# A ring of seven decay slots across PSUM and SBUF, one buffer for the input planes, and new instruction lists for every engine

## The chip, the cores and the metric

One Trainium2 chip, one of its cores. The metric is the device time of one execution in microseconds (us), the median of several runs.

## The reference

Eight colour images of 256 x 256 go through three stages. The first makes the tokens: the grey image, convolved with two Scharr filters, h = (|gx| + |gy|) / 2; a row of the picture is a token of 256 values. The second is a Mamba block with ternary weights (sign of W, scaled) and activations rounded to 8 bits; the third is a low-rank feed-forward. Cut to what matters:

```python
h = edges(x)                                     # [8, 256 tokens, 256]
xi, z = split(bitlinear(layernorm(h), W_in))     # 512 channels each
xs = silu(causal_conv4(xi) + conv_b)
dt, Bm, Cm = split(bitlinear(xs, W_x))           # 64, 16, 16
delta = softplus(bitlinear(dt, W_dt))            # [tokens, 512]
deltaA = exp(delta[..., None] * A)               # the decay, 16 states
BX = delta[..., None] * Bm[:, :, None, :] * xs[..., None]
hs[t] = deltaA[t] * hs[t - 1] + BX[t]            # for each channel and state
y = sum_n(hs * Cm) + D * xs
h = h + bitlinear(silu(z) * y, W_out)
h = h + gelu(layernorm(h) @ U1 @ V1 + b1) @ U2 @ V2 + b2
```

## The kernel before

All eight images run on one core, one behind the other and overlapped. Channels lie on the 128 partitions, so 512 channels are four tiles, and 256 tokens lie along the free dimension. An image has 16 states. For each state n the work on the scan goes through five engines:

1. ScalarE makes the decay (`decay`, line 726): for each half of the channels (two tiles, 512 values per partition, `HALF`) two exponentials of `delta * A[:, n]`. It writes them to slot `q % BANKS` of `dA`, three banks of PSUM; q counts the half-states over all images. Column 0 of each tile stays zero (`rings` sets it once), so that the scan starts anew at each tile. Before it writes, it waits until scan `q - BANKS` is done.
2. B times dx (`b_times_dx`) makes BX, 128 x 1024, one buffer of `BX` in a ring of four. Seven states (`VECTOR_STATES`: 0 to 3, 8 to 10) are made on VectorE, from B broadcast in a PSUM bank `Y` by TensorE (`b_row`). Nine (`POOL_STATES`: 4 to 7, 11 to 15) are made on GpSimd (line 356) from `Bb`, B in SBUF, which a DMA broadcasts to all partitions.
3. VectorE scans (`scan`, line 1294): one `tensor_tensor_scan` of 128 x 512 for each half, from a decay slot and half of a BX, into `hs`, a ring of four in SBUF.
4. GpSimd multiplies `hs` by C in place (`c_times_h`, line 367), 128 x 1024, with `Cb` broadcast in SBUF by DMAs, in four groups of four states.
5. TensorE transposes `hs` and adds it into `y_ps` (`add_state`), two banks of PSUM.

GpSimd has one more job per image, `dx = xs * delta` (line 344). It cannot read PSUM. The other stages of the neighbouring images lie between: image p + 1 goes through grey, edges, quantisation, projection, convolution, softplus while image p is scanned, and image p - 1 through gate, output projection and the feed-forward. They share the PSUM banks `Xa`, `Xb` and `Y`.

Input planes come to `ximg`, two buffers (`i % 2`), each 128 x 2 x 3 x 256, and the rows on either side of the middle to `xhalo`, also two. The DMAs are all issued by SyncE (SP), in a fixed order: `load_colours`, `load_halo`, `rows_out` (B and C to DRAM), `b_rows` and `c_rows` (back, broadcast), `store`.

What sets the order is written out by hand for each engine: a `prologue`, a `phase(p)` for p = 0 to 6 and an `epilogue`, each a list of calls. Every call waits for semaphores and then issues its instructions; an engine goes through its list in that order only, so a call that waits holds all that stand behind it. Waits are written as `wait(engine, name, i, count)`: until image i has counted up to `count`.

The decay and the scan, before:

```python
wait(act, "scan", 0, q - BANKS + 1)
for e in range(2):
    et = 2 * half + e
    last = act.activation(dA[:, q % BANKS, e * TOK + 1:(e + 1) * TOK], delta[:, i % 2, et, 1:],
                          ACT.Exp, scale=A[:, et, n:n + 1])
last.then_inc(S["decay"], 1)
...
wait(dve, "decay", 0, q + 1)
dve.tensor_tensor_scan(hs[:, g % RING, part], dA[:, q % BANKS, :], BX[:, g % RING, part], 0.0,
                       ALU.mult, ALU.add).then_inc(S["scan"], 1)
```

ScalarE's functions sit in table sets; `preload_act_table_set` in its list loads one (`natural_log_exp`, `silu`, `gelu`).

Of the kernel before, what the change touches and what calls it, by code (L numbers as in the profile page):

```python
# [26 lines left out]
BANKS = 3  # L27
ROUND = 1.5 * 2.0 ** 23
# [42 lines left out]
def vit_tower_kernel(nc, x, scharr, W_in, conv_w, conv_b, W_x, W_dt, A_log, D, W_out,  # L71
                     U1, V1, b1, U2, V2, b2, out):
    with ExitStack() as ctx:
# [49 lines left out]
        ximg = sb("ximg", [P, 2, LT, COLOURS, DIM])  # L123
        xhalo = sb("xhalo", [96, 2, 2, DIM])
# [30 lines left out]
        Cb = sb("Cb", [P, STATES, TOK])  # L155
        BX = sb("BX", [P, RING, UNIT])
# [25 lines left out]
        X = (Xa, Xb)  # L182
        tail = (Y, Xa)
# [10 lines left out]
        def _(sp):  # L194
            @of_image
            def load_colours(i):
                wait(sp, "gray_ps", i - 2, 1)
                for r in range(LT):
                    sp.dma_start(ximg[:, i % 2, r, :, :], x[i, :, r * P:(r + 1) * P, :].rearrange("c q w -> q c w")
                                 ).then_inc(S[f"x_in{i % 2}"], 16)  # L200

            @of_image
            def load_halo(i):

                wait(sp, "edges_ps", i - 2, 2)
                if i == 0:
                    sp.wait_ge(S["zeroed"], 1)
                for dj in range(3):
                    lo, hi = max(0, 1 - dj), min(DIM, DIM + 1 - dj)
                    sp.dma_start(xhalo[dj:dj + 65:32, i % 2, :, lo:hi],  # L210
# [111 lines left out]
        def _(pool):  # L322
# [52 lines left out]
            def phase(p):  # L375
                c_times_h(p, 0)
                c_times_h(p, 1)
                b_times_dx(p, 4)
                c_times_h(p, 2)
                b_times_dx(p, 5)  # L380
                c_times_h(p, 3)
                b_times_dx(p, 6)
# [3 lines left out]
                c_times_h(p, 6)  # L386
                b_times_dx(p, 11)
                c_times_h(p, 7)
                c_times_h(p, 8)
                b_times_dx(p, 12)  # L390
                c_times_h(p, 9)
                c_times_h(p, 10)
                c_times_h(p, 11)
                b_times_dx(p, 13)
                b_times_dx(p, 14)
                c_times_h(p, 12)
                b_times_dx(p, 15)
# [5 lines left out]
            def epilogue():  # L403
                c_times_h(7, 0)
                c_times_h(7, 1)
                c_times_h(7, 2)
                b_times_dx(7, 4)
                b_times_dx(7, 5)
                c_times_h(7, 3)
                c_times_h(7, 4)  # L410
                b_times_dx(7, 6)
                b_times_dx(7, 7)
                c_times_h(7, 5)
                c_times_h(7, 6)
                b_times_dx(7, 11)
                c_times_h(7, 7)
                b_times_dx(7, 12)
                c_times_h(7, 8)
# [3 lines left out]
                b_times_dx(7, 13)  # L422
# [14 lines left out]
        def _(act):  # L437
# [278 lines left out]
            def decay(i, n, half):  # L716
# [13 lines left out]
            def prologue():  # L730
# [16 lines left out]
                weight_abs(1)  # L747
                weight_abs(2)
# [18 lines left out]
                weight_copy(1)  # L767
# [5 lines left out]
                softplus_ln(0, 1)  # L773
                decay(0, 0, 0)
                gray(1)
# [4 lines left out]
                abs_edge(1, 0)  # L780

            def phase(p):
                decay(p, 2, 1)
                decay(p, 3, 0)
                abs_edge(p + 1, 1)
# [1184 lines left out]
```

## Time and profile before

| | |
|---|---|
| three runs, median (lowest, highest) | 620.84 us (614.63, 623.12) |
| the profiled execution, its own time | 622.32 us |
| its span, first to last instruction | 620.5 us |
| granted clock of TensorE, mean (share of 2.4 GHz) | 0.879 |
| instructions | 8569 |
| moved by DMA | 38.18 MB, 17.5% of 16 engines on the main queue |

The span has three parts: a prologue up to the first scan, a loop in which one image after another is scanned, and a tail in which the last image leaves. In the loop several engines run beside each other, each in its own order. The engine to find is the one that is hardly ever idle there, and then the waits that make up its idle time. Busy time of GpSimd and VectorE counts an instruction from its start to its end, with whatever slows it inside. In the rows, POOL is GpSimd, DVE is VectorE, ACT is ScalarE, PE is TensorE and PEld its weight loads.

### The profile page before, as it was taken

Reading aid. Unit: us, or ns where it says so; the run is one execution under the profiler, and the core shown is the slowest. Engines: PE = TensorE matmul, PEld = TensorE weight load, DVE = VectorE, ACT = ScalarE, POOL = GpSimd, SP = SyncE. Lnnn points to the kernel's source line nnn. Section 1 sums busy time; section 2 is a strip of 40 time slices with the busy share of each in tenths; the row PEclk is TensorE's granted clock in tenths of the full one; section 3 lists DMA queues with packets and bytes.
Section 4 is the critical chain, followed back from the end, with each engine's and each line's share of the span. In section 5 each row is a group of like instructions: output and inputs, shape, how many; then the busy total and the mean of one; then the engine's idle time right before and its main releaser. Section 6 shows DMA issues by size and latency. Waiting matters only on the chain. (4 is left out here: it accounts for less than half of the span.)

```text
span 620.5 us, 8569 instructions
## 1 busy us (share of the span) xinstructions
PE 503.5 (81%) x2856; PEld 412.7 (67%) x2856; DVE 504.6 (81%) x866; ACT 465.0 (75%) x1050; POOL 495.9 (80%) x234
## 2 busy tenths in 40 slices
PE   5777884988798979977997989897988796657867
PEld 4554773777677866876677767785777665545747
DVE  7424989799989997999799997999799978885630
ACT  1754788778987897789887887789968977576461
POOL 5201799998899889888998898988998898999800
PEclk9785998699899987999899978997999878785856
DMA  6006400610015000700062003500160004200001
GB/s 180 0 2 204 154 1 1 205 62 1 1 67 217 1 1 3 254 27 2 1 199 86 1 2 104 180 1 1 38 196 2 1 1 146 86 1 1 1 0 35
DMA packets 21871, 38.18 MB, mean 62 GB/s; under 512 B 5609, under 2 KB 15242, under 8 KB 21827
## 3 DMA queue, kind: packets, MB, share of 16 engines
q1 hardware_dynamic: 19875, 35.73, 17.5%
q10 hardware_dynamic: 1952, 1.90, 1.0%
q8 instruction: 23, 0.38, 0.2%
q14 instruction: 21, 0.17, 0.1%
HBM read 35.27 MB, written 2.36 MB: 61 GB/s over the span
## 5 line engine op out<-in xcount | busy, mean ns | idle before, releaser
L367 POOL TENSOR_TENSOR hs<-hs,Cb 128x1024 f32<-128x1024 f32 x128 | 298.9, 2360 | 22.5 <-DVE hs L1294 22.4
L1294 DVE TENSOR_TENSOR_SCAN hs<-dA,BX 128x512 f32<-128x512 f32 x256 | 296.7, 1207 | 21.7 <-issue 11.7
L726 ACT ACTIVATE dA<-delta,A 128x255 f32<-128x255 f32 x512 | 214.6, 464 | 32.9 <-DVE hs L1294 31.3
L356 POOL TENSOR_TENSOR BX<-dx,Bb 128x1024 f32<-128x1024 f32 x72 | 169.0, 2358 | 14.5 <-DVE hs L1294 14.5
L1462 PE MATMUL y_ps<-eye_c,hs 128*128 128x128 f32 x1024 | 141.8, 292 | 13.7 <-POOL hs L367 13.7
L1462 PEld LDWEIGHTS y_ps<-eye_c,hs 128*128 128x128 f32 x1024 | 127.1, 152 | 25.7 <-POOL hs L367 16.4
L1278 DVE TENSOR_TENSOR BX<-dx,Y 128x1024 f32<-128x1024 f32 x56 | 67.0, 1210 | 6.9 <-issue 2.5
L344 POOL TENSOR_TENSOR dx<-xs,delta 128x1024 f32<-128x1024 f32 x8 | 18.8, 2349 | 49.4 <-DVE delta L1173 49.3
L1462 PE MATMUL Y<-eye_c,bc 128*128 128x128 f32 x112 | 20.6, 306 | 27.8 <-DVE BX L1278 17.0
L1462 PEld LDWEIGHTS Y<-eye_c,bc 128*128 128x128 f32 x112 | 14.1, 152 | 34.2 <-issue 33.4
L1507 PE MATMUL Xb<-ximg,grey_i 128*128 128x256 f32 x96 | 28.4, 456 | 8.6 <-DMA ximg<-in_x_dram 5.3
L1649 PE MATMUL y_ps<-D_i,xs 128*128 128x128 f32 x128 | 18.0, 299 | 18.8 <-DVE u L1182 18.8
L1507 PEld LDWEIGHTS Xb<-ximg,grey_i 128*128 128x128 f32 x96 | 21.4, 231 | 14.6 <-DMA ximg<-in_x_dram 8.0
L1571 PE MATMUL Xa<-xi,conv_i 128*128 128x256 f32 x128 | 30.4, 392 | 0.2 <-DVE xi L1091 0.2
L1649 PEld LDWEIGHTS y_ps<-D_i,xs 128*128 128x128 f32 x128 | 16.6, 209 | 20.5 <-DVE u L1182 20.5
L1730 PE MATMUL Y<-Hs,U2s 128*64 128x256 f32 x112 | 29.8, 427 | 0.0
L1571 PE MATMUL Xb<-xi,conv_i 128*128 128x256 f32 x128 | 29.0, 379 | 0.0
L1524 PE MATMUL Xa<-gp,band 128*128 128x256 f32 x96 | 23.9, 385 | 4.4 <-issue 2.5
L1571 PEld LDWEIGHTS Xa<-xi,conv_i 128*128 128x128 f32 x128 | 24.5, 197 | 4.2 <-DVE xi L1091 0.8
L1571 PEld LDWEIGHTS Xb<-xi,conv_i 128*128 128x128 f32 x128 | 24.1, 189 | 3.4
L1051 DVE TENSOR_SCALAR cols<-cols,w_stat 128x1 f32<-128x1 f32 x48 | 10.7, 263 | 17.1 <-ACT cols L495 17.1
L1730 PEld LDWEIGHTS Y<-Hs,U2s 128*64 128x64 f32 x112 | 16.7, 156 | 11.6 <-issue 4.7
(241 smaller groups left out, 856.2 us busy)
## 6 DMA issues: line engine op xcount, KB each, us to landing
Cb<-bc_dram SPq DMA_DIRECT2D x32, 512.0 KB, 4.3
ximg<-in_x_dram SPq DMA_DIRECT2D x16, 384.0 KB, 7.5
Bb<-bc_dram SPq DMA_DIRECT2D x8, 640.0 KB, 8.8
Bb<-bc_dram SPq DMA_DIRECT2D x8, 512.0 KB, 5.3
out_dram<-h SPq DMA_DIRECT2D x7, 256.0 KB, 7.9
Cb<-in_L_attn_W_in_dram ACTq DMA_DIRECT2D x1, 1024.0 KB, 6.4
BX<-in_L_attn_W_out_dram ACTq DMA_DIRECT2D x1, 512.0 KB, 6.8
xhalo<-in_x_dram SPq DMA_DIRECT2D x16, 6.0 KB
```

The costliest lines, as they stand in the source:

```text
L344: pool.tensor_tensor(dx[:, i % 2, :, :], xs[:, :, :], delta[:, i % 2, :, :], ALU.mult).then_inc(S["dx"], 1)
L356: pool.tensor_tensor(BX[:, g % RING, :].rearrange("p (t w) -> p t w", t=ET), dx[:, i % 2, :, :], Bb[:, k, :].unsqueeze(1).to_broadcast([P, ...
L367: pool.tensor_tensor(part, part, Cb[:, n, :].unsqueeze(1).to_broadcast([P, ET, TOK]), ALU.mult).then_inc(S["hc_done"], 1)
L726: last = act.activation(dA[:, q % BANKS, e * TOK + 1:(e + 1) * TOK], delta[:, i % 2, et, 1:], ACT.Exp, scale=A[:, et, n:n + 1])
L1278: dve.tensor_tensor(BX[:, g % RING, :].rearrange("p (t w) -> p t w", t=ET), dx[:, i % 2, :, :], Y[:, at * TOK:(at + 1) * TOK].unsqueeze(1) ...
L1294: dve.tensor_tensor_scan(hs[:, g % RING, part], dA[:, q % BANKS, :], BX[:, g % RING, part], 0.0, ALU.mult, ALU.add).then_inc(S["scan"], 1)
L1462: return pe.matmul(dst, src, idn, start=start, stop=True, is_transpose=True, skip_group_check=True)
L1507: last = pe.matmul(Xb[:, r * DIM:(r + 1) * DIM], grey_i[:, c, :], ximg[:, i % 2, r, c, :], start=(c == 0), stop=(c == COLOURS - 1))
L1524: pe.matmul(dst, band[:, k, dj, :], gp[:, lt, dj:dj + DIM], start=(dj == 0), stop=False)
L1571: last = pe.matmul(dst, conv_i[:, et, j, :], xi[:, et, j:j + TOK], start=(j == 0), stop=(j == TAPS - 1))
L1649: last = pe.matmul(y_ps[:, lt, et * P:(et + 1) * P], xs[:, et, lt * P:(lt + 1) * P], D_i[:, et, :], start=(et == 0), stop=True, skip_group ...
L1730: last = pe.matmul(Y[0:LOW, 0:TOK], U2s[:, ft, :], Hs[:, ft, :], start=(ft == 0), stop=(ft == FT - 1))
```

## The change

Five things change; what is computed stays.

- **The ring.** `DEPTH = 7` slots in place of `BANKS = 3`. Slots 0 to 2 are the three banks of `dA` as before, slots 3 to 6 are a new SBUF tensor `dS`, 128 x 4 x 512 fp32. ScalarE waits for scan `q - 7` instead of `q - 3`. `rings` zeroes the first columns of `dS` too, and those that wait for it wait for 2.
- **The input.** `ximg` and `xhalo` have one buffer. The load of image i waits for the grey (edges) matmuls of image i - 1, where it waited for those of i - 2.
- **Waits on VectorE.** `h_scale`, `x_scale` and `u_scale` also wait for the `os_in`, `os_x` and `os_out` of the image before, and these for their own scale.
- **The lists.** The prologue, phase and epilogue of SP, GpSimd, ScalarE, VectorE and TensorE are ordered anew.
- **Table loads.** In ScalarE's new phase `z_silu` and `x_silu` have a load of the silu set each, and `natural_log_exp` is loaded again behind each and once more behind `h2_rstd`: seven loads in a phase, where four were.

```diff
+SLOTS = 4
+DEPTH = BANKS + SLOTS
...
-        ximg = sb("ximg", [P, 2, LT, COLOURS, DIM])
-        xhalo = sb("xhalo", [96, 2, 2, DIM])
+        ximg = sb("ximg", [P, LT, COLOURS, DIM])
+        xhalo = sb("xhalo", [96, 2, DIM])
...
+        dS = sb("dS", [P, SLOTS, HALF])
...
+        def decay_slot(q):
+            s = q % DEPTH
+            return dA[:, s, :] if s < BANKS else dS[:, s - BANKS, :]
...
             def load_colours(i):
-                wait(sp, "gray_ps", i - 2, 1)
+                wait(sp, "gray_ps", i - 1, 1)
...
             def load_halo(i):
-                wait(sp, "edges_ps", i - 2, 2)
+                wait(sp, "edges_ps", i - 1, 2)
...
@@ SP, phase
                 c_rows(p, 0)
                 b_rows(p, 0)
-                c_rows(p, 2)
+                store(p - 2)
                 load_colours(p + 2)
-                store(p - 2)
                 b_rows(p, 1)
                 c_rows(p, 3)
+                c_rows(p, 1)
                 rows_out(p + 1)
-                c_rows(p + 1, 1)
+                c_rows(p + 1, 2)
                 load_halo(p + 2)
...
@@ GpSimd, phase
                 c_times_h(p, 0)
+                b_times_dx(p, 4)
+                b_times_dx(p, 5)
                 c_times_h(p, 1)
-                b_times_dx(p, 4)
                 c_times_h(p, 2)
-                b_times_dx(p, 5)
+                b_times_dx(p, 6)
                 c_times_h(p, 3)
-                b_times_dx(p, 6)
                 b_times_dx(p, 7)
...
@@ ScalarE, decay
-                    act.wait_ge(S["rings"], 1)
-                wait(act, "scan", 0, q - BANKS + 1)
+                    act.wait_ge(S["rings"], 2)
+                wait(act, "scan", 0, q - DEPTH + 1)
...
-                    last = act.activation(dA[:, q % BANKS, e * TOK + 1:(e + 1) * TOK], delta[:, i % 2, et, 1:],
+                    last = act.activation(decay_slot(q)[:, e * TOK + 1:(e + 1) * TOK], delta[:, i % 2, et, 1:],
...
@@ ScalarE, epilogue
                 t_sumsq(1)
-                t_rstd(0)
                 t_quant(0)
                 t_quant(1)
                 t_uqT_copy(0)
+                t_rstd(0)
+                t_rstd(1)
                 t_uqT_copy(1)
-                t_rstd(1)
...
@@ VectorE, rings
+                starts = dS[:, :, :].rearrange("p s (t w) -> p s t w", w=TOK)[:, :, :, 0:1]
+                dve.memset(starts, 0.0).then_inc(S["rings"], 1)
...
             def h_scale(i):
                 wait(dve, "hc", i, 2)
+                wait(dve, "os_in", i - 1, 2)
...
             def os_in(i):
                 wait(dve, "h_f", i, 1)
+                wait(dve, "h_scale", i, 3)
...
@@ VectorE, scan
-                dve.tensor_tensor_scan(hs[:, g % RING, part], dA[:, q % BANKS, :], BX[:, g % RING, part], 0.0,
+                dve.tensor_tensor_scan(hs[:, g % RING, part], decay_slot(q), BX[:, g % RING, part], 0.0,
                                        ALU.mult, ALU.add).then_inc(S["scan"], 1)
...
```

`x_scale`, `os_x`, `u_scale` and `os_out` get their waits in the same way. In ScalarE's prologue `weight_copy(1)` goes from ahead of `softplus_abs(0, 0)` to behind `softplus_ln(0, 1)`.

VectorE, inside a phase, in the stretch of states 7 to 11. `hs<-dA,BX` is a scan with its decay in PSUM, `hs<-dS,BX` one with it in SBUF, `BX<-dx,Y` is `b_times_dx`, `cols` are columns of scales. Before:

```order
L1278 TENSOR_TENSOR BX<-dx,Y 128x1024
L1294 SCALAR_TENSOR_TENSOR hs<-dA,BX 128x512 x2
L1278 TENSOR_TENSOR BX<-dx,Y 128x1024
L1219 TENSOR_SCALAR cols<-mv,cols 128x1 x2
L1294 SCALAR_TENSOR_TENSOR hs<-dA,BX 128x512
L1278 TENSOR_TENSOR BX<-dx,Y 128x1024
L1294 SCALAR_TENSOR_TENSOR hs<-dA,BX 128x512 x6
```

And now, from the same multiplications of image 1:

```order
L1296 TENSOR_TENSOR BX<-dx,Y 128x1024 x2
L1312 SCALAR_TENSOR_TENSOR hs<-dS,BX 128x512
L1312 SCALAR_TENSOR_TENSOR hs<-dA,BX 128x512
L1296 TENSOR_TENSOR BX<-dx,Y 128x1024
L1111 TENSOR_REDUCE cols<-Xa 128x1
L1111 TENSOR_REDUCE cols<-Xb 128x1
L1312 SCALAR_TENSOR_TENSOR hs<-dA,BX 128x512
L1068 TENSOR_SCALAR cols<-cols 128x1 x2
L1071 RECIPROCAL cols<-cols 128x2
L1312 SCALAR_TENSOR_TENSOR hs<-dA,BX 128x512
L1312 SCALAR_TENSOR_TENSOR hs<-dS,BX 128x512
```

The multiplications of states 8 and 9 stand together now, `x_amax` and `x_scale` (lines 1111, 1068, 1071) have come in behind them, and scans of `dS` follow those of `dA` in the turn of the ring.

ScalarE, from `h_quant` of the next image (`hc<-hc,cols`) to the decays of state 7. `gz` is `z_silu`, `xs` is `x_silu`. Before:

```order
L536 ACTIVATE hc<-hc,cols 128x256 x2
L618 ACTIVATE u<-u,cols 128x512 x2
L543 ACTIVATE qT<-Xa 128x512
L550 ACTIVATE bcast<-Xb 128x256
L624 ACTIVATE uqT<-Y 128x4x128
L493 ACTIVATE cols<-cols,eps 128x2
L495 ACTIVATE cols<-cols 128x2
L624 ACTIVATE uqT<-Y 128x4x128
L726 ACTIVATE dA<-delta,A 128x255 x12
L808 ACT_TABLE_LOAD
L561 ACTIVATE xs<-Xa,cbs 128x256 x2
```

Now:

```order
L544 ACTIVATE hc<-hc,cols 128x256 x2
L813 ACT_TABLE_LOAD
L667 ACTIVATE gz<-Y,zsh 128x512
L558 ACTIVATE bcast<-Xb 128x256
L551 ACTIVATE qT<-Xa 128x512
L667 ACTIVATE gz<-Y,zsh 128x512
L818 ACT_TABLE_LOAD
L501 ACTIVATE cols<-mv,eps 128x2
L503 ACTIVATE cols<-cols 128x2
L820 ACT_TABLE_LOAD
```

`z_silu` has moved ahead of six decays and has its own pair of loads, with a third one behind `h2_rstd`; `x_silu` follows later with its own.

## Rows read from the trace of the kernel before

**Rows 1.** The page's first part: engine, busy us, share, instructions.

```profile
PE 503.5 (81%) x2856; PEld 412.7 (67%) x2856; DVE 504.6 (81%) x866; ACT 465.0 (75%) x1050; POOL 495.9 (80%) x234
```

**Rows 2.** A window of six images: stretch, its us, busy us (count) by engine.

```profile
core 0: us, PE busy (x) PEld busy (x) DVE busy (x) ACT busy (x) POOL busy (x), PEclk, DMA share, GB/s
119.14:518.20 399.06, 347.98 (x2088) 286.33 (x2086) 364.57 (x600) 333.24 (x768) 362.36 (x158) 0.94 0.19 63
```

**Rows 3.** GpSimd's timeline: start us, us, engine line op tiles xcount [idle before <-releaser].

```profile
64.87 4.67 POOL L367 TENSOR_TENSOR hs<-hs,Cb 128x1024 f32<-128x1024 f32 x2 [4.78 <-DVE hs L1294]
...
119.14 2.35 POOL L344 TENSOR_TENSOR dx<-xs,delta 128x1024 f32<-128x1024 f32 x1
...
387.37 11.64 POOL L367 TENSOR_TENSOR hs<-hs,Cb 128x1024 f32<-128x1024 f32 x5
...
518.20 2.35 POOL L344 TENSOR_TENSOR dx<-xs,delta 128x1024 f32<-128x1024 f32 x1 [2.89 <-DVE delta L1173]
...
579.37 9.29 POOL L367 TENSOR_TENSOR hs<-hs,Cb 128x1024 f32<-128x1024 f32 x4 [2.15 <-DVE hs L1294]
```

**Rows 4.** The list of waits: who waited for whom, us in total, times, longest.

```profile
ACT dA L726 <- DVE hs L1294: 31.3, 64, 2.5
...
POOL hs L367 <- DVE hs L1294: 22.4, 17, 4.8
...
POOL BX L356 <- DVE hs L1294: 14.5, 8, 2.1
...
DVE hs L1294 <- ACT dA L726: 5.4, 5, 1.9
```

**Rows 5.** Durations ns min/median/max of products and scans, and six scans in VectorE's timeline.

```profile
L367 POOL TENSOR_TENSOR hs<-hs,Cb x128: 2337/2362/2379, 64.9 to 586.3; 128x1024 f32<-128x1024 f32 x128
...
L1294 DVE TENSOR_TENSOR_SCAN hs<-dA,BX x256: 1190/1203/1225, 62.4 to 584.7; 128x512 f32<-128x512 f32 x128
...
361.16 6.79 DVE L1294 TENSOR_TENSOR_SCAN hs<-dA,BX 128x512 f32<-128x512 f32 x6
```

**Rows 6.** The prologue's overlap: L334 from 7.0 and from 11.2 us, L998, L334's busy time.

```profile
L334 POOL TENSOR_SCALAR conv_i<-ident,cws x6: 657/681/847, 7.1 to 10.6; 128x128 f32<-128x128 f32 x6
...
L334 POOL TENSOR_SCALAR conv_i<-ident,cws x11: 597/597/657, 10.6 to 16.4; 128x128 f32<-128x128 f32 x11
...
L998 DVE SCALAR_TENSOR_TENSOR band<-ident,taps,band x12: 339/354/454, 7.3 to 10.7; 128x128 f32<-128x128 f32 x12
...
7.07:11.15 4.08, 4.08 (x6) 1.00 1.04 314
```

**Rows 7.** Groups of instructions: line, op, tiles xcount | busy us, mean ns | idle before.

```profile
L808 ACT ACT_TABLE_LOAD x7 | 9.0, 1283 | 0.1
...
L530 ACT ACTIVATE hc<-h,h_mv 128x256 f32<-128x256 f32 x16 | 8.0, 500 | 0.5
...
L561 ACT ACTIVATE xs<-Xa,cbs 128x256 f32<-128x256 f32 x16 | 6.7, 470 | 3.4 <-PE Xa L1571 3.3
...
L1097 DVE TENSOR_REDUCE cols<-Xa 128x1 f32<-128x512 f32 x8 | 5.5, 692 | 8.8 <-ACT junk L567 8.8
...
L1073 DVE TENSOR_REDUCE cols<-hc 128x2 f32<-128x512 f32 x8 | 5.3, 664 | 1.1 <-ACT hc L530 1.1
```

**Rows 8.** DMA issues of the page: tiles xcount, KB each, median us to landing.

```profile
Cb<-bc_dram SPq DMA_DIRECT2D x32, 512.0 KB, 4.3
ximg<-in_x_dram SPq DMA_DIRECT2D x16, 384.0 KB, 7.5
...
Bb<-bc_dram SPq DMA_DIRECT2D x8, 512.0 KB, 5.3
```

**Rows 9.** Timeline of ScalarE in the prologue and VectorE in the loop.

```profile
52.94 0.60 ACT L597 ACTIVATE W<-Xb 128x512 f32<-128x512 f32 x1 [1.25 <-PE Xb L1622]
...
328.65 0.42 DVE L1064 TENSOR_TENSOR h<-Xa,ea 128x256 f32<-128x256 f32 x1
329.10 0.43 DVE L1066 BATCH_NORM_STATS2 h_st<-h 128x6 f32<-128x256 f32 x1
```

More of the change, by code:

```diff
@@ L386, in phase @@
                 c_times_h(p, 6)
+                c_times_h(p, 7)
                 b_times_dx(p, 11)
-                c_times_h(p, 7)
                 c_times_h(p, 8)
                 b_times_dx(p, 12)
+                b_times_dx(p, 13)
                 c_times_h(p, 9)
@@ L403, in epilogue @@
             def epilogue():
+                b_times_dx(7, 4)
                 c_times_h(7, 0)
+                b_times_dx(7, 5)
                 c_times_h(7, 1)
                 c_times_h(7, 2)
-                b_times_dx(7, 4)
-                b_times_dx(7, 5)
+                b_times_dx(7, 6)
+                b_times_dx(7, 7)
                 c_times_h(7, 3)
                 c_times_h(7, 4)
-                b_times_dx(7, 6)
-                b_times_dx(7, 7)
                 c_times_h(7, 5)
                 c_times_h(7, 6)
+                c_times_h(7, 7)
                 b_times_dx(7, 11)
-                c_times_h(7, 7)
                 b_times_dx(7, 12)
+                b_times_dx(7, 13)
                 c_times_h(7, 8)
@@ L773, in prologue @@
                 softplus_ln(0, 1)
+                weight_copy(1)
                 decay(0, 0, 0)
-                gray(1)
                 decay(0, 0, 1)
@@ L856, in phase @@
                 softplus_ln(p + 1, 1)
+                decay(p, 14, 1)
+                q2_copy(p - 1)
                 decay(p, 15, 0)
                 decay(p, 15, 1)
-                gray(p + 2)
                 decay(p + 1, 0, 0)
                 decay(p + 1, 0, 1)
+                gray(p + 2)
                 decay(p + 1, 1, 0)
@@ L864, in phase @@
                 decay(p + 1, 2, 0)
-                abs_edge(p + 2, 0)
+                decay(p + 1, 2, 1)
             def epilogue():
-                decay(7, 2, 1)
+                u_sumsq(6, 0)
+                u_sumsq(6, 1)
                 decay(7, 3, 0)
@@ L902, in epilogue @@
                 decay(7, 12, 0)
+                pT_copy(6)
                 decay(7, 12, 1)
-                pT_copy(6)
+                decay(7, 13, 0)
+                decay(7, 13, 1)
+                decay(7, 14, 0)
+                decay(7, 14, 1)
+                decay(7, 15, 0)
                 act.preload_act_table_set("gelu_apprx_tanh_and_others")
@@ L1102, in x_scale @@
                 wait(dve, "x_amax", i, 2)
+                wait(dve, "os_x", i - 1, 2)
                 least_scale(i, "x_scale", 2, "x_amax", "x_t", "x_r", LEAST)
@@ L1107, in os_x @@
                 wait(dve, "x_f", i, 1)
+                wait(dve, "x_scale", i, 2)
                 for lt in range(LT):
@@ L1186, in u_scale @@
                 wait(dve, "u", i, 2)
+                wait(dve, "os_out", i - 1, 2)
                 dve.tensor_reduce(col["u_amax"], u[:, :, :], AX.X, ALU.max, apply_absolute_value=True
@@ L1194, in os_out @@
                 wait(dve, "u_f", i, 1)
+                wait(dve, "u_scale", i, 3)
                 for lt in range(LT):
@@ L1311, in prologue @@
                 os_in(0)
+                weight_copy(0)
                 weight_sum(2)
-                weight_copy(0)
+                weight_sum(3)
                 xi_tile(0, 0)
                 xi_tile(0, 1)
-                weight_sum(3)
                 weight_mean(1)
@@ L1377, in phase @@
                 scan(p, 11, 1)
-                os_x(p + 1)
                 dt_scale(p + 1)
@@ L1402, in epilogue @@
                 b_times_dx(7, 2)
-                scan(7, 2, 0)
-                scan(7, 2, 1)
                 b_times_dx(7, 3)
@@ L1407, in epilogue @@
                 gate(6, 1)
+                scan(7, 2, 0)
+                scan(7, 2, 1)
                 u_scale(6)
@@ L1426, in epilogue @@
                 scan(7, 9, 0)
+                scan(7, 9, 1)
                 b_times_dx(7, 10)
-                scan(7, 9, 1)
                 scan(7, 10, 0)
```

263 lines of the change are left out of this document (128 added, 135 removed).

## The prediction

> **What bounds the kernel now.** I read the page's busy shares first [rows 1]: GpSimd 495.9 us, VectorE 504.6 and ScalarE 465.0 of a 620.5 us span. Over a whole run with a prologue and a tail that says little, so a window of the middle comes next [rows 2]. It goes from the `dx` of image 1 at 119.14 us to that of image 7 at 518.20 [rows 3]: six images, 66.5 us each. In it VectorE is busy 364.6 us, GpSimd 362.4, ScalarE 333.2; per image that is 60.8, 60.4 and 55.5. TensorE has 58.0, of pipelined time. The reader is to see that two engines work over nine tenths of every image and a third is close. GpSimd's timeline [rows 3] says what its time is made of: an image has 26 multiplies (16 `c_times_h`, 9 `b_times_dx`, 1 `dx`), and five in a row take 11.64 us, 2.33 us each, so 60.5 us are work and 6.0 are idle. What it idles for is in the list of waits [rows 4]: 22.4 and 14.5 us for scans over the run, and 2.89 us before the `dx` at 518.20 for `delta` [rows 3]. So GpSimd bounds the middle, with VectorE right beside it. The list also has the wait that the ring makes: ScalarE 31.3 us for scans. ScalarE is not the bound, and VectorE waits for a decay only 5.4 us in all [rows 4]. The three-slot ring thus costs little directly.
>
> **The ring of seven.** Of slots 0 to 6 three stay in PSUM. 256 scans go round seven slots: 36 rounds of four plus one is 145 scans that now read both the decay and BX from SBUF, 18.1 per image. The order of VectorE after the change shows them in runs of two to four.
> What is removed: of the 5.4 us of VectorE and the GpSimd waits behind it. At most all idle time of GpSimd goes, 6.0 us per image; I give the deeper ring and the new lists 4.0 of it, because one wait of about 2 us (for `delta`, which hangs on the softplus) has nothing in the change that shortens it.
> What is added: a second SBUF input on VectorE, beside GpSimd, which reads two SBUF operands nearly all the time. In the loop before there is no such pair. Apart from a few that are one column wide, every VectorE operation there has one operand in PSUM or is single, and the 128 GpSimd multiplies are all 2337 to 2379 ns, the 256 scans 1190 to 1225 [rows 5]: no sign of contention. But the prologue has one place, from 7.3 us on, where 12 `scalar_tensor_tensor` of `band` read two SBUF tensors while GpSimd builds `conv_i` [rows 6]. The six GpSimd instructions in that stretch take 657 to 847 ns, 4.08 us together; the eleven behind it 597 at the median. So 4.08 − 6 × 0.597 = 0.50 us is lost on GpSimd. On VectorE the same instruction is 339 ns when free and up to 454, 0.11 us more. The pair does collide.
> The Trainium skill ("SBUF — State Buffer", Who interferes with whom) says why: a VectorE instruction with two SBUF inputs takes its second input through a read interface that it shares with GpSimd, and whichever started first blocks the other until it is done. This case's 657 to 847 against 597 ns agrees in kind; whether a whole scan is held off, no row of before shows. By that rule the sum is the upper one of the two below.
> The bounds per SBUF scan, for GpSimd: from below, nothing; then the prologue's loss scaled by elements, 0.50 us over 12 × 128 elements, 0.17 us for 512; from above the scan's whole turn, 6.79/6 = 1.13 us [rows 5]. VectorE in its turn waits between nothing and a whole multiply, 2.33 us. I take the upper value for GpSimd, 1.13, and half a multiply, 1.17, for VectorE. The reason is the shape of the rows: `conv_i` at 128 elements is 597 ns and the two-operand multiply at 1024 is 2360, so most of `conv_i` is fixed cost and it seldom wants the operand at the moment VectorE does, while in the multiply nearly all the time is reading. A loss that was rare there is certain here.
> GpSimd: 60.5 + 18.1 × 1.13 = 81.0 us per image. VectorE: 60.8 + 18.1 × 1.17 = 82.0. They come out level, and one can't hide in the other. With 2.0 us of idle time left on GpSimd, 83 us per image.
> The main part, from GpSimd's first `c_times_h` at 64.9 to the end of its last at 588.7 us, is 524 us, 65.5 for each of 8 images [rows 3]; at 83 it is 664, so +140 us.
> Where VectorE's scan loses: GpSimd wants its output for `c_times_h`, and GpSimd's BX is late for the next scan; both are in the two sums. TensorE's `add_state` waits behind and has room.
>
> **Writing decays to SBUF.** ScalarE writes 290 of its 512 exponentials to SBUF. A 256-column activation from SBUF to SBUF is 500 ns, one that reads PSUM is 470 [rows 7]: +0.03 us, 1.1 us per image if writing there costs the same.
> **Table loads.** `z_silu` now stands apart from `x_silu`, and `natural_log` is loaded twice in a row: seven loads in a phase instead of four, 7 × 3 = 21 more at 1.28 us [rows 7], 3.8 us per image. ScalarE goes from 55.5 [rows 2] to 60.4 of 66.5. With the period at 83 this is hidden; without contention it makes ScalarE as full as GpSimd, and caps the gain.
> **The scan itself.** The same reduction over 512 elements takes 664 ns from SBUF and 692 from PSUM [rows 7], so a scan may be 0.03 us shorter, 145 × 0.03 = 4 us on VectorE; I count none. The Trainium skill ("Perfetto Trace Analysis", Optimizing Scalar/DVE Operations) puts VectorE's access at about 60 ns in SBUF and 125 in PSUM; by that it would be some 9 us. The rows show under half, and VectorE's sum above is left without either.
>
> **One buffer for the planes.** `load_colours(p + 2)` now waits for `gray` of image p + 1, which the phase before has issued; the next user is `gray(p + 2)` at the phase's end, tens of us on, and a load lands in 7.5 us [rows 8]. Nothing. If the cover were gone it would be those 7.5 us, on TensorE.
> **SP's queue.** The group of Cb loaded ahead is now group 2, which waits for `c_times_h(p, 11)` where it waited for `(p, 7)`; behind it stand the halo, group 0 and `b_rows(·, 0)` of the next image. By their landing times group 0 is there 4.3 + 4.3 = 8.6 us later and the B rows after 13.9 [rows 8]. GpSimd asks for group 0 after two BX, one `dx` and four products, seven multiplies or 16.3 us, and for the B rows 2.3 us after that. It fits by 4.7 us, and by more in a longer period. If the cover were gone it would be a wait of GpSimd of a few us per image, at most the 5.3 us of one load.
> **Added waits** of `h_scale`, `os_in`, `x_scale`, `os_x`, `u_scale`, `os_out` are on VectorE's own work, done earlier in its list; nobody is released later. Between nothing and 0.03 us each (from 329.07 to 329.10 us, the gap before an instruction that waits for the one ahead of it [rows 9]), under 2 us in all. I count none.
> **Prologue and tail.** `weight_copy(1)` goes behind the softplus: before, ScalarE waited 1.25 us for TensorE right behind it [rows 9], so nothing is won. It now delays `rings` and the first decay a little, but the first scan starts at 62.4 us [rows 5], when its BX is there. In the tail `t_rstd(0)`, two activations of one column, leaves the front of `t_quant(0)`; each is shorter than the 0.47 us of 256 columns [rows 7], so at best −0.9. The other moves ahead of the first scan are worth ±1 by the same kind of row. I count −1 together.
>
> **The sum.** The profiled execution was 622.3 us, 1.8 around its span, 0.2% over the median of 620.8. 622.3 + 140 − 1 = 761; I say 760.
>
> **Rivals.**
> 1. The reads of the two engines interleave, element by element. GpSimd takes 2.33 us for 2 × 1024 reads, 1.14 ns each; a scan's 512 cost it 0.58 us, 10.6 per image: 60.5 + 10.6 + 2 = 73.1, × 8 = 585, +61: 683. For it: delays of 0.11 us on VectorE are short. Against: GpSimd's went up to 0.25 us at 128 elements, where 128 × 1.14 ns would be 0.15.
> 2. The collision stays as rare as in the prologue, and the new lists work. This ends faster. Place: GpSimd's waits in the loop [rows 4]. Price: 6.0 us of idle go to about 3, as ScalarE (60.4) and VectorE (60.8) fill up too; (66.5 − 63.5) × 7 = 21, so 601. It decides if an SBUF scan costs GpSimd under 0.1 us. For it: uncontended rows are very steady. Against: six of six GpSimd instructions in the overlap are longer.
> 3. The scaled loss of 0.17 us holds: 3.1 us per image against 3 won; the change then does not show, 622.
> 4. VectorE is the one that always loses, a whole multiply each time: 60.8 + 18.1 × 2.33 = 103 per image, +298, 920. GpSimd would then be idle for 40%, so it can't be blocking every time; it only lifts the upper end.
>
> **How the numbers follow.** Forecast 0.58 (about 725 to 825), rival 1 0.22, rival 2 0.13, rival 3 0.07. A measurement of this kernel tells about 2% from no change. Faster by over 2% is rival 2, 0.13; within 2% rival 3, 0.07; slower 0.80. The range takes in the forecast and most of rival 1 and leaves out rivals 2 and 3: 640 to 825.
>
> **What would show it.** Right: GpSimd multiplies that are no longer steady at 2.36 us but reach 3.4, only where a scan reads `dS`; scans of `dS` that reach 2 to 3.5 us while those of `dA` stay at 1.2; GpSimd busy (with its blocking counted as busy) some 640 us. `dx` starts 83 us apart. Rival 1: multiplies of 2.6 to 2.9 us and scans little changed. Wrong altogether: both groups as steady as before, and GpSimd's idle time per image under 4 us. The deep ring is seen to work if ScalarE's 31.3 us wait for scans falls below 10.

## The result, and the profile after

The changed kernel takes 757.86 us (757.13 to 759.48) against 621.98 before, the median of four executions: a ratio of 1.224, 95% interval 1.213 to 1.235. The first part of the page of its profile, where [rows 1] stand for before:

```profile
PE 544.2 (72%) x2848; PEld 440.3 (58%) x2856; DVE 672.9 (89%) x867; ACT 492.7 (65%) x1070; POOL 582.8 (77%) x234
```

VectorE grew by 168.3 us of busy time with one instruction more, GpSimd by 86.9 with the same 234. Nothing was added for them to do, so instructions have become longer. The busy times are those of the profiled executions. The window from the `dx` of image 1 to that of image 7, as in [rows 2] (columns: stretch, its us, then busy us of PE, PEld, DVE, ACT, POOL):

```profile
140.49:634.47 493.98, 376.29 (x2050) 304.84 (x2056) 486.30 (x600) 357.00 (x780) 427.15 (x157) 0.86 0.15 51
```

An image takes 493.98/6 = 82.3 us. VectorE is busy 81.1 of them, 98%, GpSimd 71.2, ScalarE 59.5. VectorE is now alone at the bound; GpSimd has 11.1 us per image left. The durations of scans and multiplies (ns, min/median/max), to be laid beside [rows 5]:

```profile
L1312 DVE TENSOR_TENSOR_SCAN hs<-dS,BX x145: 1190/2522/3444, 73.3 to 716.9; 128x512 f32<-128x512 f32 x145
L1312 DVE TENSOR_TENSOR_SCAN hs<-dA,BX x111: 1189/1196/1224, 68.9 to 715.8; 128x512 f32<-128x512 f32 x111
```

```profile
L375 POOL TENSOR_TENSOR hs<-hs,Cb x128: 2332/2366/3297, 71.3 to 721.3; 128x1024 f32<-128x1024 f32 x128
```

```profile
L364 POOL TENSOR_TENSOR BX<-dx,Bb x72: 2340/3220/3367, 73.7 to 709.3; 128x1024 f32<-128x1024 f32 x72
```

The first two lines decide the case. One source line, one shape, one engine; with the decay in PSUM all 111 scans lie within 35 ns of each other, with it in SBUF they reach 3444. The groups give the means and the sums (busy us, mean ns | idle before):

```profile
L375 POOL TENSOR_TENSOR hs<-hs,Cb 128x1024 f32<-128x1024 f32 x128 | 346.6, 2721 | 65.8 <-DVE hs L1312 65.8
L1312 DVE TENSOR_TENSOR_SCAN hs<-dS,BX 128x512 f32<-128x512 f32 x145 | 344.4, 2408 | 4.7 <-ACT dS L734 4.3
L364 POOL TENSOR_TENSOR BX<-dx,Bb 128x1024 f32<-128x1024 f32 x72 | 205.3, 2861 | 9.3 <-DVE hs L1312 9.2
...
L734 ACT ACTIVATE dS<-delta,A 128x255 f32<-128x255 f32 x290 | 125.2, 496 | 33.4 <-DVE hs L1312 23.0
L1312 DVE TENSOR_TENSOR_SCAN hs<-dA,BX 128x512 f32<-128x512 f32 x111 | 129.5, 1199 | 2.6 <-PE y_ps L1480 2.4
L734 ACT ACTIVATE dA<-delta,A 128x255 f32<-128x255 f32 x222 | 92.5, 461 | 2.9 <-DVE hs L1312 2.5
```

A scan of `dS` is 2408 − 1199 = 1209 ns longer at the mean, 145 of them 175 us. GpSimd's products with C wait for scans 65.8 us where it was 22.4 [rows 4]. One meeting in the timeline of both engines (start us, us, engine):

```profile
375.98 4.65 POOL L364 TENSOR_TENSOR BX<-dx,Bb 128x1024 f32<-128x1024 f32 x2
...
378.31 7.76 DVE L1312 TENSOR_TENSOR_SCAN hs<-dS,BX 128x512 f32<-128x512 f32 x3
...
380.59 3.27 POOL L375 TENSOR_TENSOR hs<-hs,Cb 128x1024 f32<-128x1024 f32 x1
```

Three scans that need 3.4 us take 7.76. They meet two multiplies: the second `b_times_dx`, which ends at 380.63, and the `c_times_h` behind it, which takes 3.27 us in place of 2.36.

The span splits like this. First `c_times_h` at 71.34 us, 6.5 later than in [rows 3]. Main part up to the end of the last, 712.54 + 11.09 = 723.6: 652.3 us against 523.8, +128.5. Tail 32.97 against 31.84, +1.1. Together 136.1, the whole difference of the spans (756.6 − 620.5).

```profile
71.34 2.37 POOL L375 TENSOR_TENSOR hs<-hs,Cb 128x1024 f32<-128x1024 f32 x1 [6.34 <-DVE hs L1312]
...
712.54 11.09 POOL L375 TENSOR_TENSOR hs<-hs,Cb 128x1024 f32<-128x1024 f32 x4
```

### The profile page after: what moved, and what is told of

The parts are those of the page before. It is cut to its first block and busy times, and to the rows that moved or that the text cites. A ratio compares the mean times of both kernels' runs of the same rounds, so it can differ in the third digit from the quotient of the medians.

```text
span 756.6 us, 8625 instructions
## 1 busy us (share of the span) xinstructions
PE 544.2 (72%) x2848; PEld 440.3 (58%) x2856; DVE 672.9 (89%) x867; ACT 492.7 (65%) x1070; POOL 582.8 (77%) x234
## 3 DMA queue, kind: packets, MB, share of 16 engines
HBM read 35.27 MB, written 2.36 MB: 50 GB/s over the span
## 5 line engine op out<-in xcount | busy, mean ns | idle before, releaser
L375 POOL TENSOR_TENSOR hs<-hs,Cb 128x1024 f32<-128x1024 f32 x128 | 346.6, 2721 | 65.8 <-DVE hs L1312 65.8
L1312 DVE TENSOR_TENSOR_SCAN hs<-dS,BX 128x512 f32<-128x512 f32 x145 | 344.4, 2408 | 4.7 <-ACT dS L734 4.3
L364 POOL TENSOR_TENSOR BX<-dx,Bb 128x1024 f32<-128x1024 f32 x72 | 205.3, 2861 | 9.3 <-DVE hs L1312 9.2
L1480 PE MATMUL y_ps<-eye_c,hs 128*128 128x128 f32 x1024 | 157.2, 313 | 39.0 <-POOL hs L375 39.0
L1480 PEld LDWEIGHTS y_ps<-eye_c,hs 128*128 128x128 f32 x1024 | 140.2, 163 | 54.9 <-POOL hs L375 45.5
L734 ACT ACTIVATE dS<-delta,A 128x255 f32<-128x255 f32 x290 | 125.2, 496 | 33.4 <-DVE hs L1312 23.0
L1312 DVE TENSOR_TENSOR_SCAN hs<-dA,BX 128x512 f32<-128x512 f32 x111 | 129.5, 1199 | 2.6 <-PE y_ps L1480 2.4
L734 ACT ACTIVATE dA<-delta,A 128x255 f32<-128x255 f32 x222 | 92.5, 461 | 2.9 <-DVE hs L1312 2.5
L1296 DVE TENSOR_TENSOR BX<-dx,Y 128x1024 f32<-128x1024 f32 x56 | 65.8, 1198 | 3.8 <-PE Y L1480 3.6
L1589 PE MATMUL Xa<-xi,conv_i 128*128 128x256 f32 x128 | 33.9, 424 | 6.2 <-DVE xi L1105 6.2
L1589 PEld LDWEIGHTS Xa<-xi,conv_i 128*128 128x128 f32 x128 | 26.9, 216 | 11.2 <-DVE xi L1105 6.9
L620 ACT ACTIVATE junk<-u 128x512 bf16<-128x512 f32 x14 | 8.7, 622 | 32.4 <-DVE u L1198 32.4
L1667 PE MATMUL y_ps<-D_i,xs 128*128 128x128 f32 x128 | 19.4, 314 | 13.7 <-DVE u L1198 13.7
```

Of the source, the lines that this page charges most:

```text
L364: pool.tensor_tensor(BX[:, g % RING, :].rearrange("p (t w) -> p t w", t=ET), dx[:, i % 2, :, :], Bb[:, k, :].unsqueeze(1).to_broadcast([P, ...
L375: pool.tensor_tensor(part, part, Cb[:, n, :].unsqueeze(1).to_broadcast([P, ET, TOK]), ALU.mult).then_inc(S["hc_done"], 1)
L734: last = act.activation(decay_slot(q)[:, e * TOK + 1:(e + 1) * TOK], delta[:, i % 2, et, 1:], ACT.Exp, scale=A[:, et, n:n + 1])
L1296: dve.tensor_tensor(BX[:, g % RING, :].rearrange("p (t w) -> p t w", t=ET), dx[:, i % 2, :, :], Y[:, at * TOK:(at + 1) * TOK].unsqueeze(1) ...
L1312: dve.tensor_tensor_scan(hs[:, g % RING, part], decay_slot(q), BX[:, g % RING, part], 0.0, ALU.mult, ALU.add).then_inc(S["scan"], 1)
L1480: return pe.matmul(dst, src, idn, start=start, stop=True, is_transpose=True, skip_group_check=True)
```

## The experiments

Theory A: a VectorE instruction with two SBUF inputs and a GpSimd instruction that reads SBUF exclude each other, so that one waits until the other is done, and that makes the main part's loss. Rivals: B, the new lists or their extra table loads make it; C, the reads of the two only interleave, so that both run on, each a little slower.

### The ring alone, on the old lists

```diff
 # before.py: the ring of seven and the single input buffer, no list changed
-                wait(act, "scan", 0, q - BANKS + 1)
+                wait(act, "scan", 0, q - DEPTH + 1)
...
-                dve.tensor_tensor_scan(hs[:, g % RING, part], dA[:, q % BANKS, :], BX[:, g % RING, part], 0.0,
+                dve.tensor_tensor_scan(hs[:, g % RING, part], decay_slot(q), BX[:, g % RING, part], 0.0,
```

> The kernel before with its old lists and its four table loads, but with the ring of seven (3 PSUM, 4 SBUF) and one input buffer. Theory A (an SBUF scan and a GpSimd multiply exclude each other, and that is the whole loss): 145 SBUF scans as in the changed kernel, each 1.2 us longer, GpSimd multiplies up to 3.3 us, total 735 to 775 us. Theory B (the new lists or their 21 extra table loads make the loss): the old lists stay at 610 to 630 us and SBUF scans at 1.2 us.

761.36 us, ratio 1.229 (1.221 to 1.237). A count of 145 scans with two SBUF inputs is long again, the other 111 are not:

```profile
L1305 DVE TENSOR_TENSOR_SCAN hs<-dS,BX x145: 1190/2448/3433, 67.7 to 725.0; 128x512 f32<-128x512 f32 x145
L1305 DVE TENSOR_TENSOR_SCAN hs<-dA,BX x111: 1187/1192/1225, 64.3 to 723.8; 128x512 f32<-128x512 f32 x111
```

B falls for the whole: the old lists with four loads lose as much. The ratios of the two kernels have overlapping intervals, and the totals differ by 3.5 us. They are near each other by a balance: in the middle `dx` starts every 84.0 us with the old lists (from 139.03 to 643.27) and every 82.3 with the new, and prologue and tail take most of that gain back.

### The conflict taken away, on the new lists

```diff
+                if q % DEPTH < BANKS:
                     dve.tensor_tensor_scan(hs[:, g % RING, part], decay_slot(q), BX[:, g % RING, part], 0.0,
                                            ALU.mult, ALU.add).then_inc(S["scan"], 1)
+                else:
+                    dve.tensor_reduce(hs[:, g % RING, half * HALF:half * HALF + 1], BX[:, g % RING, :], AX.X, ALU.max
+                                      ).then_inc(S["scan"], 1)
```

> The changed kernel, where each of the 145 scans with its decay in dS is left out and replaced by a tensor_reduce over 1024 elements of BX: one SBUF input, about the same 1.2 us. Lists, ring depth, waits and table loads stay. Theory A: the loss is gone, all GpSimd multiplies are at 2.36 us, total 595 to 625 us (my rival 2 said 601 for the new lists without contention). Theory B: total stays over 700 us.

637.66 us, ratio 1.028 (1.019 to 1.038). The replacement takes 1205 ns, and GpSimd's products are back at 2366 on the mean:

```profile
L375 POOL TENSOR_TENSOR hs<-hs,Cb 128x1024 f32<-128x1024 f32 x128 | 299.8, 2366 | 40.3 <-DVE hs L1314 24.1 <-DVE hs L1317 16.2
L1317 DVE TENSOR_REDUCE hs<-BX 128x1 f32<-128x1024 f32 x145 | 170.1, 1205 | 4.1 <-ACT dS L734 3.6
```

120 of the 136 us go with the SBUF scans. That it is their second SBUF input, and not the kind of instruction, is shown by the next experiment, where the same scan with its decay in PSUM is not held. But I had expected 595 to 625, and missed: the new lists, free of contention, are slower than the old kernel. That is taken up below.

### The pair by itself

A kernel with none of the computation, stages one behind the other. The core of it, cut:

```python
# the stage with both: 12 scans, two SBUF inputs, beside 12 multiplies
dve.tensor_tensor_scan(h_pp[:, k, 0:512], a_sb[:, 0:512], b_sb[:, 0:512], 0.0, ALU.mult, ALU.add)
pool.tensor_tensor(g_pp[:, k, :], c_sb[:, :], d_sb[:, :], ALU.mult)
# then: decay a_ps in PSUM; then SBUF scans beside pool.memset(g_pp[:, k, :], 0.5); then
dve.tensor_tensor(h_pp[:, k, :], a_sb[:, :], b_sb[:, :], ALU.mult)
```

> A kernel that leaves out all of the computation and only measures the pair, stage by stage: 8 scans of 128x512 from SBUF alone, 8 GpSimd multiplies of 128x1024 alone, 12 SBUF scans beside 12 multiplies, 12 scans with the decay in PSUM beside 6 multiplies, 12 SBUF scans beside 12 GpSimd memsets (which read nothing), 8 VectorE products of two SBUF tensors 128x1024 beside 8 multiplies. Theory A (exclusive, whoever starts first): alone 1.2 and 2.36 us; together the two take turns, a pair takes 3.3 to 3.6 us; with PSUM and with memset both at their lone times; the VectorE product pair also takes turns. Theory C (the reads interleave): together scans at 1.2 to 1.5 us and multiplies near 2.9 us, so 12 scans end in under 18 us.

Its timeline by stage in one execution, both engines (start us, us, engine, line, tiles, count); here `a_ps` is in PSUM, all else in SBUF:

```profile
3.63 9.03 DVE L99 TENSOR_TENSOR_SCAN h_pp<-a_sb,b_sb 128x512 f32<-128x512 f32 x8
12.81 18.42 POOL L131 TENSOR_TENSOR g_pp<-c_sb,d_sb 128x1024 f32<-128x1024 f32 x8 [10.24 <-DVE h_pp L99]
31.27 36.59 DVE L104 TENSOR_TENSOR_SCAN h_pp<-a_sb,b_sb 128x512 f32<-128x512 f32 x12 [18.60 <-POOL g_pp L131]
31.31 38.68 POOL L134 TENSOR_TENSOR g_pp<-c_sb,d_sb 128x1024 f32<-128x1024 f32 x12
70.02 13.48 DVE L109 TENSOR_TENSOR_SCAN h_pp<-a_ps,b_sb 128x512 f32<-128x512 f32 x12 [2.17 <-POOL g_pp L134]
70.13 13.83 POOL L139 TENSOR_TENSOR g_pp<-c_sb,d_sb 128x1024 f32<-128x1024 f32 x6
84.00 13.49 DVE L114 TENSOR_TENSOR_SCAN h_pp<-a_sb,b_sb 128x512 f32<-128x512 f32 x12 [0.50 <-POOL g_pp L139]
84.08 10.78 POOL L144 MEMSET g_pp<- 128x1024 f32 x12
97.57 25.29 POOL L148 TENSOR_TENSOR g_pp<-c_sb,d_sb 128x1024 f32<-128x1024 f32 x8 [2.71 <-DVE h_pp L114]
97.60 26.35 DVE L119 TENSOR_TENSOR h_pp<-a_sb,b_sb 128x1024 f32<-128x1024 f32 x8
```

Alone a scan takes its turn in 9.03/8 = 1.13 us and a multiply in 18.42/8 = 2.30. Together 12 of each take 38.68 us, 3.22 a pair, where the sum of the turns is 3.43: they go one after the other, but for 0.2 us of each pair. With the decay in PSUM, or beside a GpSimd that only writes, 12 scans take 13.5 us as alone. A product of two SBUF tensors on VectorE takes turns too: 3.29 us a pair (26.35/8), where the product of the same size with one operand in PSUM, `BX<-dx,Y`, has a mean of 1198 ns in the changed kernel; alone from SBUF it was not run. C falls: by interleaving, 12 scans would have ended in under 18 us, and they took 36.59. The single durations of the third and fourth lines (ns, min/median/max):

```profile
L104 DVE TENSOR_TENSOR_SCAN h_pp<-a_sb,b_sb x12: 1225/3292/3297, 31.3 to 64.6; 128x512 f32<-128x512 f32 x12
```

```profile
L134 POOL TENSOR_TENSOR g_pp<-c_sb,d_sb x12: 3250/3252/3315, 31.3 to 66.7; 128x1024 f32<-128x1024 f32 x12
```

Alone the medians were 1200 and 2342 ns. In strict turns a scan is held 3.29 − 1.20 = 2.09 us and a multiply 3.25 − 2.34 = 0.91.

### The dose

The dose is the number of scans that read their decay from SBUF. Ring of four, one slot of it in SBUF (`SLOTS = 1`), and ring of three, all in SBUF, both on the old lists. `USED` is the number of slots in PSUM.

```diff
+USED = 3      # 0 for the ring of three in SBUF
+SLOTS = 1     # 3 for the ring of three in SBUF
+DEPTH = USED + SLOTS
...
+        def decay_slot(q):
+            s = q % DEPTH
+            return dA[:, s, :] if s < USED else dS[:, s - USED, :]
```

> The kernel before with four slots, three in PSUM and one in SBUF: 64 SBUF scans in place of 145. Theory A: VectorE 60.8 + 8 x 1.2 = 70.4 us per image, plus 1 to 2 of waits, so 8 x (72 - 65.5) = +50: 660 to 690 us. If the loss had a threshold (slack swallows the first scans): 620 to 640 us. Theory B: 615 to 625.

> The kernel before with its ring of three slots, all of them in SBUF: 256 SBUF scans. The dose so far: 64 of them +43 us, 145 +140 us on the old lists. Theory A, each waits 1.2 us: VectorE 60.8 + 32 x 1.2 = 99.2 us per image, total 860 to 900 us. If GpSimd, idle by then, blocks less often: 820 to 860. If VectorE waits for a whole multiply each time as in the lone pair (2.09 us): over 1000 us.

| SBUF scans (old lists) | us | ratio | VectorE busy | longer, per SBUF scan |
|---|---|---|---|---|
| 0 | 620.8 | 1 | 504.6 | |
| 64 | 663.4 | 1.071 (1.062 to 1.081) | 565.3 | 0.95 us |
| 145 (ring of seven) | 761.4 | 1.229 (1.221 to 1.237) | 674.6 | 1.17 us |
| 256 | 868.3 | 1.399 (1.390 to 1.409) | 787.4 | 1.10 us |

The fifth column is the growth of VectorE's busy time over the count. Each SBUF scan costs about one microsecond of VectorE. The first 64 cost the kernel 43 us, 0.67 each; the next 81 cost 98, 1.2 each: the likely reason is that VectorE first fills its 5.7 idle us per image (8 x 5.7 = 46, of which it can't use all). All three times lay in the ranges for A.

### The conflict by reads, in the kernel

```diff
-                pool.tensor_tensor(part, part, Cb[:, n, :].unsqueeze(1).to_broadcast([P, ET, TOK]),
-                                   ALU.mult).then_inc(S["hc_done"], 1)
+                pool.memset(part, 0.5).then_inc(S["hc_done"], 1)
```

> The changed kernel where GpSimd's products with C are left out and replaced by a memset of the same 128x1024 tile (it writes SBUF and reads nothing; 0.95 us each). B times dx and dx stay. Theory A with reads as the conflict: SBUF scans beside a memset take 1.2 us, only those beside the 80 multiplies that read are longer, so their mean falls from 2.4 to about 1.6 us, and no memset is over 1.0 us. If writing conflicts too: memsets up to 1.9 us. VectorE's 60.8 + 18 x 0.4 = 68 us per image would bound it, total 620 to 660 us.

652.26 us in a single execution. Scans of `dS` have a mean of 1518 ns, and half of them are at their lone time; the longest still reach 3402, beside a `b_times_dx`, which reads SBUF as before. The memsets, 128 of them, are never held:

```profile
L1311 DVE TENSOR_TENSOR_SCAN hs<-dS,BX x145: 1190/1200/3402, 73.8 to 616.4; 128x512 f32<-128x512 f32 x145
```

```profile
L375 POOL MEMSET hs<- x128: 942/952/971, 71.7 to 617.7; 128x1024 f32 x128
```

GpSimd is busy only 51% here, so the time says little of the product's own cost; the durations are the point.

### Where the new lists lose

First the prologue. In the changed kernel SP issues the halo's DMAs ahead of `load_channels`. ScalarE's timeline after (`gp<-Xb` is `gray(0)`, `A<-A` is `rates()`):

```profile
15.12 0.26 ACT L482 ACTIVATE A<-A 128x64 f32<-128x64 f32 x1 [5.98 <-DMA A<-in_L_attn_A_log_dram]
15.28 0.58 ACT L490 ACTIVATE gp<-Xb 128x512 f32<-128x512 f32 x1
```

`rates()` waits for A, and `gray(0)`, which needs nothing of it, stands behind it. Before, they ran at 9.20 and 10.78 us. The edit puts the channels' DMAs, A among them, ahead of the halo again.

```diff
-                load_halo(0)
                 load_channels()
+                load_halo(0)
                 load_colours(1)
```

> The changed kernel with one edit in SP's prologue: load_channels() ahead of load_halo(0), as it was before. In the changed kernel A lands at 15.1 us, ScalarE's rates() waits for it and gray(0) behind that runs at 15.28 us where it ran at 10.78 before. If that order is what makes the prologue late: gray(0) back at about 10.8, GpSimd's first dx from 62.7 to 57 to 59 us, total 4 to 6 us less, 752 to 754. If the prologue has another cause that ends last (weight_abs moved ahead, DMA order): within 1 us of 757.9.

754.21 us (752.65 to 755.02), 3.6 less than the 757.86 of the changed kernel, which ran in another set of runs. `gray(0)` runs at 10.17 us, the first `dx` at 58.44 instead of 62.65, the first `c_times_h` at 67.05 instead of 71.34. So 4.3 of the 6.5 us are this one order; I had expected 4 to 6 on the total, and it gave a little less. The other 2.2 are no more than traces with the old order of loads differ by: in the seven with the old lists, the first `dx` starts anywhere from 57.6 to 60.5 us.

Then the loop.

> The old lists with the ring of seven and one input buffer, the 145 SBUF scans left out and replaced by the one-input reduction of 1.2 us. It shows what the deeper ring is worth by itself. If the ring of three cost something: below 612 us. If ScalarE's 31.3 us wait was off the path: 617 to 624 us, with that wait gone. The difference of 637.7 us (new lists, same replacement) to it is the cost of the new lists with their loads; I expect 15 to 20 us.

The edit is that of the conflict taken away, on the kernel of the first experiment. 615.58 us (615.06 to 615.92), ratio 0.989 (0.983 to 0.995). `dx` starts every 65.3 us instead of 66.5. ScalarE's 31.3 us wait for scans is gone (0.2 left). So the deeper ring is worth about 1% where it costs no contention, and too little to pay. The time lies between the two ranges that I had given, and it hides a little of the ring's worth: this kernel also zeroes `hs` ahead of its first scan, 3.47 us of VectorE, and its first `c_times_h` comes 9.3 us behind the first `dx` where it was 7.1 before. New lists against old, with the same replacement: 637.66 − 615.58 = 22 us, where I had expected 15 to 20; `dx` starts every 69.0 us there.

> The kernel before with seven table loads in a phase, as in the changed kernel: a silu and a natural_log load around qT_copy and scale_copy, which stand where z_silu now stands, and natural_log a second time behind the silu functions. 21 more loads of 1.28 us. If ScalarE's idle time (10.9 us per image) hides them: 619 to 625 us. If they delay the chain hq - qT - xi - conv - xs - delta, on which GpSimd's dx hangs: up to 3.8 us per image, 640 to 648 us. I expect about half of that, 628 to 638 us, and that this is most of the 22 us between new and old lists without contention.

```diff
                 u_quant(p - 1, 1)
+                act.preload_act_table_set("silu_and_others")
                 qT_copy(p + 1)
                 scale_copy(p + 1)
+                act.preload_act_table_set("natural_log_exp_and_others")
...
                 z_silu(p, 1)
                 act.preload_act_table_set("natural_log_exp_and_others")
+                act.preload_act_table_set("natural_log_exp_and_others")
                 decay(p, 7, 1)
```

637.87 us, ratio 1.029 (1.022 to 1.036). The expectation counted 21 more loads, the trace has 14 (1064 instructions of ScalarE against 1050): the one right behind its twin, the last that the diff adds, isn't in the program. The 14, 14 x 1.28 = 18.0 us of ScalarE, cost 16.3 us against the 621.58 of the kernel before in this set of runs, 1.16 us each, though ScalarE is idle for 11.0 us per image before. `dx` starts every 68.8 us. The trace shows where it comes back: VectorE waits 15.8 us for decays where it was 5.4, and GpSimd waits 54.0 us for scans (27.5 for `b_times_dx`, 26.5 for `c_times_h`) where it was 36.9. The time lies in the range expected, 628 to 638, but that range stood for half of 21 loads, and nearly all of 14 came back in the total.

> The new lists without contention (145 SBUF scans left out, replaced by the one-input reduction), with load_channels ahead of load_halo(0) and without the natural_log load that stands twice in a row. Against 637.7 us with both: 3.6 us less from the prologue (as the same edit gave before) and 0 to 9 us (7 x 1.28) from the load: 625 to 634 us. Below 616 it would be as good as the old lists.

```diff
                 h2_rstd(p - 1)
-                act.preload_act_table_set("natural_log_exp_and_others")
                 decay(p, 7, 0)
```

627.12 us, ratio 1.011 (1.004 to 1.018), 10.5 less than with both, and in the range expected; by the experiment on SP's order some 4 are the prologue, the other 6 to 7 the loads that stood double (six of them are in the trace, 7.7 us). 11.5 us over the old lists remain (615.58). Two more loads per phase are in it, and 14 such loads cost 16.3 us on the old lists, so they can be the whole of it; what the order itself does was not separated from them.

> The changed kernel complete, SBUF scans and all, with both repairs: load_channels ahead of load_halo(0), and no natural_log load twice in a row. With the first alone it was 754.2 us. If VectorE bounds the loop now and ScalarE's loads are hidden behind it, as the prediction held: 752 to 755 us. If the chain to delta is late even there: up to 7 x 1.28 = 9 us less, 745 to 750 us.

The same two edits on the changed kernel complete: 755.04 us (753.71 to 756.42). The load that was worth 6 to 7 us without contention is worth nothing here.

### The single input buffer

```diff
-        ximg = sb("ximg", [P, 2, LT, COLOURS, DIM])
-                wait(sp, "gray_ps", i - 2, 1)
+        ximg = sb("ximg", [P, LT, COLOURS, DIM])
+                wait(sp, "gray_ps", i - 1, 1)
```

> The kernel before with only the single input buffer. My step said nothing: 618 to 624 us. If a load is late: gray matmuls that wait for ximg, up to 7.5 us per image, 630 us or more.

Three executions took 614.91, 624.26 and 625.11 us, where the kernel before ranges from 614.6 to 624.3, and a fourth 1191.64, whose cause is not known: as a time this is inconclusive. The trace says more: `dx` of images 1 and 7 at 121.05 and 520.12 us, 66.5 us per image as before. In the loop it costs nothing.

## Why the prediction was right, and where not

The time, 760 against 757.86, came out closer than its steps. The mechanism was right; that the number is within 0.3% is luck, as errors of some ten microseconds cancel in it.

**The collision.** Right, and shown four ways: the split by slot in one trace, the old lists, the replacement with one input, and the pair by itself. The Trainium skill ("SBUF — State Buffer", Who interferes with whom) calls the contention an exclusive lock, and says that a VectorE instruction with two SBUF inputs does not contend with a GpSimd instruction that only writes. The rows agree: 3.22 us a pair, and 13.5 us for 12 scans beside memsets. My reason for taking the upper bound, that the multiply reads nearly all its time and `conv_i` does not, was not tested by itself; what it led to held: in the loop a collision costs 1.21 us at the mean, where in the prologue it was slight.

**VectorE's share, 1.17 us per SBUF scan.** Measured 1.21. It is a mean between 0 (the multiply is waiting or absent) and 2.09 to 2.2 (it has just begun).

**GpSimd's share, 1.13 us.** This term was mis-sized: 86.9 us of growth over 145 scans is 0.60. In strict turns the price is 0.91, so even there 1.13 is not reached, and half of the `c_times_h` are not held at all (median 2366 ns). So GpSimd is busy 582.8 us, not the 640 named, and the two do not come out level: VectorE bounds, GpSimd has 11 us per image left, where the prediction left it 2.0. The sum stood because its other half, VectorE at 82.0 per image, was right by itself (81.1 busy of 82.3).

**The main part, +140.** Measured +128.5. I put all eight images at 83 us, where the middle ones take 82.3 and the main part comes to 652.3/8 = 81.5 an image.

**Prologue and tail, −1.** This step failed: +6.5 and +1.1. I looked at `weight_copy(1)` and passed the other moves by with "±1". The DMAs of the channels moved behind three of the halo, that of A was issued at 7.67 us where it was 4.81, and ScalarE's list turns that into a late `gray(0)`. That explains 4.3 us; the other 2.2 lie within what traces with the old order differ by. This error of 8.6 and the 11.5 of the main part nearly cancel.

**What the ring and lists give, 4.0 us of GpSimd's idle time per image.** Wrong: without contention the ring of seven gives 1.2 us per image, and the new lists take 22 us away in all. Rival 2, which made 601 of it, would have been wrong even if no conflict existed: 637.66.

**Table loads.** "Hidden at a period of 83": for one of the three extra loads in a phase the run of both repairs shows it, 755.04 against 754.21; for the others it is likely, since the old lists with four loads are no faster under contention (761.36). "Without contention they cap the gain": they did more, they cost 16 us on the old lists.

**ScalarE's 31.3 us wait for scans, below 10.** Missed: 25.5. Late scans alone are not the reason, as the ring of seven on the old lists, with the same late scans, has 5.0. Late scans and new lists together make it: with the new lists and scans on time none is left. Nor does a short wait show a gain: the kernel with 5.0 takes 761.36 us.

**Small terms.** Writing a decay to SBUF, +0.03 us: 496 against 461 ns. A scan with both inputs in SBUF is not shorter when it runs free (1190 ns at least, in PSUM 1189), so the 0.03 us from the reductions does not show in it. The Trainium skill ("Perfetto Trace Analysis", Optimizing Scalar/DVE Operations) has a smaller access time for SBUF than for PSUM; these scans do not show it. Table loads: twenty more, not 21. The single buffer: nothing in the loop. SP's queue: nothing, as GpSimd waits for no DMA of B or C in the changed kernel.

## What to carry to other kernels

Before a VectorE operand moves from PSUM to SBUF, count the SBUF tensor inputs it then has. With two, the scan and the product of this case took turns with GpSimd multiplies that read SBUF, and a meeting cost the scan up to nearly the whole of the multiply, 2.2 of 2.36 us. A buffer ring that only relieves an engine off the bound is worth what that engine's wait was worth on the path, here 1%, so its price has to be near zero. Idle time of an engine does not make more work on it free: 14 table loads on a ScalarE with 11.0 us idle per image cost 16.3 us. Look at the first ten microseconds of every queue when a list is reordered: a wait that nobody thought of, behind a DMA that has slipped, moves the whole kernel.

## What the runs showed of the hardware

- The exclusion is lopsided in strict turns: a scan of 1.20 us is held 2.09 us by a multiply of 2.34, the multiply 0.91 us by the scan. A pair takes 3.22 us where the two turns alone add up to 3.43.
- A GpSimd memset of 128x1024 (0.95 us) and a scan with two SBUF inputs run freely beside each other, 12 of each in 13.5 us.
- VectorE's product of two SBUF tensors behaves like the scan: 8 pairs of 128x1024 in 26.35 us, 3.29 each; the product alone from SBUF was not run.
- Table loads of 1.28 us on a ScalarE that was 84% busy in the loop cost 1.16 us of the total each, 16.3 us for 14, on the old lists.
- TensorE's granted clock fell from a mean of 0.879 to 0.811 in the changed kernel, and to 0.777 with 256 SBUF scans, though it had the same work. In the changed kernel TensorE waited more for `hs` before it (39.0 us against 13.7), and its busy time rose from 503.5 to 544.2 us. It was busy 76% of the loop there, so it did not set the period.
